# Transposing the normalised input by DMA instead of TensorE in the first stage of an attention and feed-forward kernel

**Profiler page.** The page is one execution under the profiler, slowest core; times in us unless marked ns, Lnnn a source line. Parts: engine busy times, 40 slices in busy tenths (PEclk is TensorE's granted clock), DMA queues, the critical chain, the costliest instruction groups (busy, mean ns, idle before and its releaser), DMA issues.

```text
span 1370.9 us, 33729 instructions
## 1 busy us (share of the span) xinstructions
PE 1305.0 (95%) x12062; PEld 843.9 (62%) x12062; DVE 1071.2 (78%) x2870; ACT 929.3 (68%) x1766; POOL 956.3 (70%) x1304
## 2 busy tenths in 40 slices
PE   4899999897999999999999999999999999999987
PEld 2444445444666666676766667676767676666754
DVE  7777878877878787887878787878788787878763
ACT  3333333226878788887878887887878787878851
POOL 1322222205889888898988888888989898888863
PEclk9999999998999999999999999999999999999999
DMA  7278766543122121222323231313222232312131
GB/s 257 85 201 217 212 189 190 159 147 79 54 58 64 33 64 41 71 56 72 79 56 91 51 87 41 86 48 89 56 76 56 71 79 58 95 46 86 41 71 62
DMA packets 141753, 125.83 MB, mean 92 GB/s; under 512 B 52434, under 2 KB 110034, under 8 KB 141586
## 3 DMA queue, kind: packets, MB, share of 16 engines
q1 hardware_dynamic: 141586, 123.67, 33.2%
HBM read 74.86 MB, written 42.21 MB: 85 GB/s over the span
## 4 chain that ended last, share of the span: by engine, by line
PE 64%; DVE 6%; ACT 3%; issue 2%; POOL 1%; DMA 0%; ACTq 0%; SPq 0%; DVEq 0%
PE bank L1330 20%; PE bank L1344 12%; PE bank L1308 9%; PE bank L177 8%; PE bank L1295 8%; PE bank L1361 6%; DVE ga L1232 1%; ACT th L1129 1%; DVE junk L200 1%; DVE mx L205 1%; DVE probs L973 1%; ACT p L1152 1%; DVE fu L1237 1%; ACT probs L1122 1%; PE bank L230 1%
## 5 line engine op out<-in xcount | busy, mean ns | idle before, releaser
L1152 ACT ACTIVATE p<-bank,s_exp 128x512 f32<-128x512 f32 x576 | 396.3, 688 | 186.6 <-PE bank L1295 178.9
L973 POOL TENSOR_TENSOR probs<-p,probs 128x512 f16<-128x512 f32 x448 | 514.2, 1158 | 0.6 <-ACT probs L1122 0.6
L1122 ACT CAST probs<-p 128x512 f16<-128x512 f32 x576 | 352.1, 611 | 0.1
L1082 POOL TENSOR_SCALAR_AFFINE_SELECT p<-p 128x256 f32<-128x256 f32 (+1 forms) x320 | 152.0, 475 | 126.8 <-ACT p L1152 126.7
L205 DVE TENSOR_REDUCE mx<-bank 128x1 f32<-128x512 f32 x264 | 180.2, 686 | 73.6 <-PE bank L177 68.8
L177 PE MATMUL bank<-k_st,q_st 96*128 96x512 f16 (+3 forms) x792 | 221.6, 328 | 15.1 <-DVE mx L205 9.3
L1308 PEld LDWEIGHTS bank<-v_sb,probs 128*128 128x128 f16 x4608 | 198.1, 97 | 51.7 <-issue 1.6
L1295 PE MATMUL bank<-q_st,k_st 98*128 98x512 f16 (+3 forms) x768 | 221.2, 329 | 6.2 <-PEq L252 4.6
L1308 PE MATMUL bank<-v_sb,probs 128*128 128x65 f16 x4608 | 213.9, 192 | 2.6 <-DVE attn L1199 2.6
L1330 PE MATMUL bank<-xt,wg 128*128 128x256 f16 x1536 | 200.2, 273 | 5.9 <-DVE fu L1237 5.6
L1330 PE MATMUL bank<-xt,wu 128*128 128x256 f16 x1536 | 199.6, 273 | 0.0
(11 more groups left out here) (114 smaller groups left out, 1612.7 us busy)
## 6 DMA issues: line engine op xcount, KB each, us to landing
q_st<-q_parts SPq DMA_DIRECT2D x201, 64.0 KB, 2.1
k_st<-k_parts SPq DMA_DIRECT2D x201, 64.0 KB, 2.0
v_sb<-v_parts SPq DMA_DIRECT2D x66, 132.0 KB, 2.2
xt<-xn_parts SPq DMA_DIRECT2D x17, 512.0 KB, 4.6
v_parts<-res SPq DMA_DIRECT2D x8, 1056.0 KB, 7.1
x_in<-in_L_attn_x SPq DMA_DIRECT2D x8, 1024.0 KB, 6.3
xn_parts<-x_t SPq DMA_DIRECT2D x16, 512.0 KB, 6.6
q_parts<-qk_st SPq DMA_DIRECT2D x32, 256.0 KB, 3.9
```

The costliest lines, as they stand in the source:

```text
L973: ops.tensor_tensor(probs[s % 2][:, LO, at], p32[k % RING][:, :], probs[s % 2][:, HI, at], ALU.subtract).then_inc(signal, 1)
L1082: nc.gpsimd.affine_select(out=at, in_=at, compare_op=ALU.is_ge, fill=0.0, base=0, pattern=[[0, blocks], [1, P]], channel_multiplier=-1).th ...
L1122: nc.scalar.copy(probs[s % 2][:, HI, u * 512:(u + 1) * 512], p32[k % RING][:, :]).then_inc(p_hi, 1)
L1152: nc.scalar.activation(p32[k % RING][:, :], st_bank[(s + u) % 2][:, :], ACT.Exp, scale=s_exp[:, :]).then_inc(exp_done, 1)
```

**Starting point.**

- time, median of 3 runs: 1374.51 us (1374.3 to 1374.57)
- profiled execution: 1372.59 us, span 1370.9 us
- PE busy: 1305.0 us (95%)
- DVE busy: 1071.2 us (78%)
- POOL busy: 956.3 us (70%)
- ACT busy: 929.3 us (68%)
- share of PE in the chain that ended last: 64%

**Task.**

```python
xn = _layernorm(x)                                # x: (4, 1024, 512) f32
q, k, v = (xn @ W.T for W in (Wq, Wk, Wv))        # 16 heads of 32, weights 512x512
scores = where(causal, q @ k.T / sqrt(32), min)
attn = softmax(scores) @ v
out = x + attn @ Wo.T + ffn(xn)
# ffn: weights rounded to float8_e4m3, 512 -> 1536 (gate, up), silu(gate) * up, 1536 -> 512, with scales
```

**Change tried.** From the second tile on, two DMAs on SP's queue, one for each half, turn x from `x_part` into `x_t`, and PE, ACT and DVE have no part in it. In tile 0 both are issued behind the last k store; in the others the high half is issued after the store of `c` = 5 and the low half after that of `c` = 7. `x_part` is laid out by blocks of 128 features, so that each DMA reads one contiguous run per partition. The writers of `x_part` wait for the DMA that read it, and the first groups of projections and the store of `x_t` wait for both DMAs. The first tile is turned by PE as before.

```diff
-X_TURNED = 10
+X_TURNED = {5: 0, 7: 1}
+X_TURNED_FIRST = {8: 0, 11: 1}
...
-        x_part = sb("x_part", [P, 2, NB, D], F16)
+        x_part = sb("x_part", [P, 2, KC, NB, P], F16)
...
+            def turn_x(w, t):
+                sp.wait_ge((xhi_done, xlo_done)[w], t + 1)
+                wait(sp, proj_mm, 12 * (t - 1))
+                wait(sp, xt_stored, 32 * (t - 1))
+                sp.dma_start_transpose(x_t[t % 2][:, w, :, :].rearrange("p k (i t) -> p (k i) t", t=P),
+                                       x_part[:, w, :, :, :].rearrange("p k i f -> p (k i f)")).then_inc(x_turned[w], 16)
...
-                sp.wait_ge(xt_act, 2 * t + 2)
-                sp.wait_ge(xt_dve, 2 * t + 2)
+                if t == 0:
+                    sp.wait_ge(xt_act, 2)
+                    sp.wait_ge(xt_dve, 2)
+                else:
+                    for w in range(2):
+                        sp.wait_ge(x_turned[w], 16 * t)
...
+                    if has_next(t) and c in (X_TURNED if t else X_TURNED_FIRST):
+                        turn_x((X_TURNED if t else X_TURNED_FIRST)[c], t + 1)
                     for i, r in FF_LOADED.get((t, c), ()):
                         load_ffn_part(i, r)
                 if t == 0:
+                    turn_x(X_TURNED_FIRST[8], 1)
+                    turn_x(X_TURNED_FIRST[11], 1)
...
             def x_high(t):
                 act.wait_ge(xn_done, t + 1)
-                wait(act, xt_mm, 4 * t)
-                nc.scalar.copy(x_part[:, HI, :, :], xn[:, :, :]).then_inc(xhi_done, 1)
+                wait(act, xt_mm, 4 * min(t, 1))
+                wait(act, x_turned[HI], 16 * (t - 1))
+                wait(act, xlo_done, t)
+                nc.scalar.copy(x_part[:, HI, :, :, :].rearrange("p k i f -> p i k f"),
+                               xn[:, :, :].rearrange("p i (k f) -> p i k f", f=P)).then_inc(xhi_done, 1)
...
-                    if c == X_TURNED and has_next(t):
-                        copy_x(t + 1, 1 - par)
...
                     if c == 0:
-                        pe.wait_ge(xt_act, 2 * t + 2)
-                        pe.wait_ge(xt_dve, 2 * t + 2)
+                        if t == 0:
+                            pe.wait_ge(xt_act, 2)
+                            pe.wait_ge(xt_dve, 2)
+                        else:
+                            for w in range(2):
+                                pe.wait_ge(x_turned[w], 16 * t)
...
-                    if t == NT - 2 and c == X_TURNED - 1:
-                        pe.wait_ge(rows.m_red, NM)
-                    if c == X_TURNED - 1 and has_next(t):
-                        turn_x(t + 1, 3 if t < 5 else 4)
```

More of the change, by code:

```diff
@@ L314, in prepare @@
         xt_mm = sem("xt_mm")
+        x_turned = [sem(f"x_turned{w}") for w in range(2)]
         xt_act = sem("xt_act")
@@ L467, in x_low @@
                 pool.wait_ge(xhi_done, t + 1)
-                wait(pool, xt_mm, 4 * t)
+                pool.wait_ge(xt_mm, 4)
+                wait(pool, x_turned[LO], 16 * (t - 1))
                 for i in range(NB):
-                    last = nc.gpsimd.tensor_tensor(x_part[:, LO, i, :], xn[:, i, :], x_part[:, HI, i, :], ALU.subtract)
+                    last = nc.gpsimd.tensor_tensor(x_part[:, LO, :, i, :], xn[:, i, :].rearrange("p (k f) -> p k f", f=P),
+                                                   x_part[:, HI, :, i, :], ALU.subtract)
                 last.then_inc(xlo_done, 1)
@@ L506, in weights_high, with copy_first_x @@
                                      scale=w_inv[:, m:m + 1]).then_inc(w_hi_done, 1)
-            def copy_x(t, par):
+            def copy_first_x():
                 for n in (0, 2):
-                    act.wait_ge(xt_mm, 4 * t + n + 1)
-                    wait(act, xt_stored, 32 * (t - 1))
-                    nc.scalar.copy(x_t[par][:, n // 2, 0:2, :], pair_of_pieces(n)).then_inc(xt_act, 1)
+                    act.wait_ge(xt_mm, n + 1)
+                    nc.scalar.copy(x_t[0][:, n // 2, 0:2, :], pair_of_pieces(n)).then_inc(xt_act, 1)
             weights_high(0)
@@ L517, in _ @@
             copy_weights(0)
-            copy_x(0, 0)
+            copy_first_x()
             weights_high(1)
@@ L614, in weights_low, with copy_first_x @@
                                                ALU.mult, ALU.subtract).then_inc(w_lo_done, 1)
-            def copy_x(t, par):
+            def copy_first_x():
                 for n in (1, 3):
-                    dve.wait_ge(xt_mm, 4 * t + n + 1)
-                    wait(dve, xt_stored, 32 * (t - 1))
-                    nc.vector.tensor_copy(x_t[par][:, n // 2, 2:4, :], pair_of_pieces(n)).then_inc(xt_dve, 1)
+                    dve.wait_ge(xt_mm, n + 1)
+                    nc.vector.tensor_copy(x_t[0][:, n // 2, 2:4, :], pair_of_pieces(n)).then_inc(xt_dve, 1)
             for k_rows in rows.k_st:
@@ L626, in first_x_low @@
                 dve.wait_ge(xhi_done, 1)
-                nc.vector.tensor_tensor(x_part[:, LO, :, :], xn[:, :, :], x_part[:, HI, :, :],
+                nc.vector.tensor_tensor(x_part[:, LO, :, :, :].rearrange("p k i f -> p i k f"),
+                                        xn[:, :, :].rearrange("p i (k f) -> p i k f", f=P),
+                                        x_part[:, HI, :, :, :].rearrange("p k i f -> p i k f"),
                                         ALU.subtract).then_inc(xlo_done, 1)
@@ L788, in _, with fill @@
         def _(pe):
-            def fill(n, part, signal):
+            def fill(n, block, signal):
                 dst = pair_of_pieces(n)
@@ L795, in fill, with turn_weights @@
                         mm = nc.tensor.transpose(dst[:, k, i * P:(i + 1) * P],
-                                                 part[:, n // 2, i, kc * P:(kc + 1) * P], ident[:, :])
+                                                 block(n // 2, i, kc), ident[:, :])
                 mm.then_inc(signal, 1)
-            def turn_weights(m, tiles):
+            def turn_weights(m):
                 for n in range(4):
@@ L804, in turn_weights, with turn_first_x @@
                     wait(pe, wt_act if n % 2 == 0 else wt_dve, 2 * m + n // 2 - 1)
-                    wait(pe, xt_act if n % 2 == 0 else xt_dve, 2 * tiles)
+                    if m > 0:
+                        pe.wait_ge(xt_act if n % 2 == 0 else xt_dve, 2)
                     pe.wait_ge(wpow_set, m + 1)
-                    fill(n, w_part[m % 2], wt_mm)
-            def turn_x(t, matrices):
+                    fill(n, lambda w, i, kc: w_part[m % 2][:, w, i, kc * P:(kc + 1) * P], wt_mm)
+            def turn_first_x():
                 for n in range(4):
[L811 to L819, removed]
+                    pe.wait_ge(xhi_done if n < 2 else xlo_done, 1)
+                    pe.wait_ge(wt_act if n % 2 == 0 else wt_dve, 1 + n // 2)
+                    fill(n, lambda w, i, kc: x_part[:, w, kc, i, :], xt_mm)
             def spread_max(m):
@@ L828, in _ @@
             spread_max(0)
-            turn_weights(0, 0)
-            turn_x(0, 1)
+            turn_weights(0)
+            turn_first_x()
             spread_max(1)
@@ L863, in tile @@
                     for m in WEIGHTS_COPIED.get((t, c + 1), ()):
-                        turn_weights(m, t + 1)
+                        turn_weights(m)
                     if t >= NT - 2:
```

**After the run.** The kernel needs nearly the same time, 0.48% less.

| | time, median | ratio to before (95% interval) |
|---|---|---|
| before | 1374.54 us (1374.3 to 1374.9) | |
| after | 1367.56 us (1366.52 to 1370.12) | 0.9952 (0.9937 to 0.9966) |

The kernel is 7.0 us faster.

What follows compares the result with a forecast made beforehand. The prediction took PE to bound the first stage, the first quarter of the span. Its terms, -12.5 - 2.2 + 5.3 + 5 = -4.4 us, gave 1370 us, range 1357 to 1395.

Steps and rivals of the forecast that it cites:

- 14.7 us and 10.3 us: First stage: gross gain from the removed turn and POOL wait, against added stalls of 5.3 and 5 us for the DMAs.
- PE bounds the stage, and ACT's and DVE's copies bring nothing.: First stage: PE busy 33.05 of 33.10 us a tile; removing copies from ACT (13.5 us) and DVE (9.0 us) gains nothing.
- The turn costs 1.78 us in each of seven tiles, 12.5 us.: PE's path in the first stage: transposes from 130.96 to 132.74 us in one tile go away, 12.5 us over seven.
- The 2.6 us behind DVE's maxima stay, since the maxima stay.: First stage: PE's 2.6 us wait behind DVE's maxima was not counted as gain, because the maxima remain.
- A deadline replaces the work: the low half must land before the next tile.: Tile ends: the low half's DMA, issued behind the last k store, must land in time; 6.6 us assumed from a plain DMA.
- only just fits: Ordinary tile: low half lands at 202.7 us, next tile begins at about 202.6; any excess over a plain DMA stalls PE.
- 5.3 us of stall behind the tile with the loads of two heads.: After that tile: low half lands at 141.6 us, against a next tile start of 138.14 less 1.78, stalling PE 5.3 us.
- 5 us in the other tiles.: First stage, the other six tiles: stalls waiting for the low half, 5 us together, put down as an estimate.
- the 2.2 us that PE had lost to POOL's low half: First stage: PE sat idle 2.2 us once, waiting for the low half from POOL; counted as gained.
- The way to a slower kernel: 10 us or more for each transposing DMA.: Seven tiles each stall 3.4 us more (24 us), giving about 1394 us; chance of a slower kernel 0.35.

**Why the prediction was right in direction, and which of its terms were mis-sized.**

The main cause, shown by two runs: with the turn taken from PE and nothing put in its place the kernel took 1352.9 us, 21.4 less than before; with the DMAs added but nobody waiting for them 1352.7 us; with PE waiting for them, which is the change, 1367.6 us. So PE's freedom brings 21.4 us, the waits for the turned halves give back 14.6 us, and 7.0 us are left (6.7 with the 1374.3 us that the kernel before took beside these runs). The prediction had 14.7 us and 10.3 us, net 4.4 us. Both terms were too small, by 6.7 and 4.3 us, and the errors partly cancelled, so its 1370 us lie so near by luck in part. Without the turn PE waits for no normalised input either. At the end of the first tile that wait and the slower matmuls behind it had cost 3.6 us before, and these count in the 21.4 us though the change did not win them.

- *PE bounds the stage, and ACT's and DVE's copies bring nothing.* Right that PE is the bound: in tiles without a pause PE is busy 31.24 of 31.24 us after. The copies were not quite free: before, the first weight load of each tile waited 0.5 us for ACT's last copy, and PE lost 0.2 us by it.
- *The turn costs 1.78 us in each of seven tiles, 12.5 us.* A little low. Without the turn each of the five tiles that had no other wait fell from 33.1 to 31.1 us, 2.0 us each: the 1.78 us of the transposes and the 0.2 us for the copy.
- *The 2.6 us behind DVE's maxima stay, since the maxima stay.* This step failed. The wait stood before the turn and was there for it alone: the turn uses the PSUM banks that the maxima are still read from, and projections use other banks. With the turn the wait went, and the last but one tile became 6.4 us shorter, where the prediction counted 1.78.
- *Clock.* The prediction had no term for it. Before, the 24 matmuls behind the wait for the low half in the first tile took 6.8 us from start to start, and those behind the wait for the maxima 6.3 us. In the same place of an undisturbed tile they take 5.4 us, so 2.3 us went with these two waits.
- *A deadline replaces the work: the low half must land before the next tile.* Right, and it is where the gain is given back. The landing was over-estimated, 6.6 us by a plain store against 5.0 us measured. That it "only just fits" in an ordinary tile came true: in the fifth tile it landed at 207.2 us, and PE started at 207.26, 0.2 us later than it would have without the wait.
- *5.3 us of stall behind the tile with the loads of two heads.* Right tile, wrong size: 8.7 us of pause and 2.9 us of slower clock behind it (48 matmuls in 13.3 us at a granted clock of 0.78, against 10.4 us). The sum took the issue of the low half from the trace of the kernel before, 30.0 us into the tile. It went out 34.3 us into it, 4.4 us later, and landed 1.1 us sooner than the 6.6 us of the sum. That tile's high half, also a transposing DMA, held SP's queue for 7.1 us. With plain DMAs in place of the transposing ones, which leave x unturned and hold the queue for 0.5 us, the low half went out 32.1 us into the tile and landed after 4.3 us, and the pause was 5.2 us. Against that run the transposing DMA made 3.4 us of the pause: 2.2 us of later issue and 1.2 us of longer landing. With the loads of the heads moved to later tiles the pause was 2.0 us, and the kernel took 1361.1 us, 6.5 less than the change as it stands. Late loads and the held queue together made the pause, and with either eased the kernel gained about 6 us.
- *5 us in the other tiles.* Near, but not where it was looked for: 3.9 us of it came before the second tile, 2.2 us of pause and 1.7 us of slower clock. There POOL computes the low half from 59.25 to 64.90 us, the DMA lands 4.3 us after its issue, and PE starts at 69.27 us. So the 2.2 us that PE had lost to POOL's low half, which the prediction counted as gained, came back in the same place behind the DMA.
- *The way to a slower kernel: 10 us or more for each transposing DMA.* No. The longest took 9.2 us, the median 5.0, on DMA engines with a share of 0.88 to 0.94. The traffic costs nothing by itself: with the DMAs added but nobody waiting the kernel took 1352.7 us, without them 1352.9.

"TRN2 transpose DMAs are as fast as regular DMAs", says the Trainium skill (Advanced Engine Details and Errata, X-Bar Transpose (TRN2)). For the landing the runs come near it: 5.0 us against 4.2 us for a plain DMA of the same bytes, the medians of 14. For the queue that issues it they don't agree: 3.1 us against 0.5.

What stays open: why the high half of that one tile held the queue for 7.1 us where others held it for 1.7 to 4.3 us. It was issued right behind a load of x, the store of q and two stores of k, and with these less bunched it was 5.6 us. Where a plain DMA stood in its place, the load of a head right behind it took 5.8 us to issue instead of 1.5, so whatever DMA comes at that moment may be held. That is not shown: no run separates the causes.

Open too is the second stage, which the prediction left untouched. In the profiled executions the first stage became 5.5 us shorter and the second 3.0 us longer, with a lower granted clock in two places. Whether the change has a part in that isn't shown. No run issued the DMAs from another queue, or moved the high half ahead of the tile's other loads.

**What to carry to other kernels.**

Work moved from a bound engine to a DMA becomes a deadline: work out when it can be issued on its queue, behind everything ahead of it there, and compare issue plus landing with the moment at which the engine would arrive. Before keeping a wait in a sum, ask which instruction it guards, since a wait that guards only the removed work goes with it. Then put a price on each pause that is left, and count the slower clock that may follow it as well.

**What the runs showed of the hardware.**

- A transposing DMA of 512 KB within SBUF holds SP's queue for 3.1 us in the median (1.7 to 7.1), a plain one for 0.5 us. It lands after 5.0 us, the plain one after 4.2 us. The Trainium skill (DMA: Bandwidth & Descriptors, Issuing engines are not separate DMA queues) calls the time to initiate a DMA "usually small relative to the DMA itself"; at 3.1 of 5.0 us this case differs, and the measurement decides.
- A DMA share of 0.97 to 1.00 took no time from PE as long as nothing waited for the added transfers.
- A pause of 8.7 us of PE was followed by 13.3 us at a granted clock of 0.78. For short pauses the length did not decide what followed: one of 2.2 us in the kernel after was followed by 22.4 us at 0.92, one of 2.0 us with the heads loaded later by 10.4 us at 1.00. A pause of 3.3 us near the end of the program left the clock at 1.00 before (12 matmuls in 2.75 us), and the same pause after was followed by 7.5 us at 0.77 (the same matmuls in 3.71 us).

The rows for the clock, two of the kernel after and one of the kernel with the heads loaded later (window, its length, busy times of PE, PEld, DVE, ACT and POOL, granted clock, DMA share, GB/s):

```profile
69.27:91.67 22.40, 22.40 (x97) 9.79 (x97) 14.58 (x27) 5.89 (x8) 8.06 (x18) 0.92 0.80 238
141.98:155.25 13.27, 13.27 (x50) 5.38 (x51) 5.18 (x12) 1.75 (x3) 2.78 (x13) 0.78 0.98 262
```

```profile
135.20:145.61 10.41, 10.41 (x49) 4.72 (x50) 7.26 (x16) 1.76 (x3) 2.53 (x12) 1.00 1.13 304
```
